# Reordering the SBUF tensors of a hypergraph layer so that matmul operands sit 64 bytes apart modulo 512

### What is the reference?

```python
def hypergraph_conv(x, adj, W, b):
    H = (adj != 0).astype(x.dtype)
    w = adj.reshape(N, -1)[:, :C]                 # first row of adj
    xw = jnp.einsum('ncd,hd->nch', x, W)
    Dn = jnp.einsum('nce,ne->nc', H, w)
    Dn = jnp.where(Dn > 0, 1.0 / Dn, 0.0)
    Be = H.sum(axis=1)
    Be = jnp.where(Be > 0, 1.0 / Be, 0.0)
    m = Be[:, :, None] * jnp.einsum('nce,nch->neh', H, xw)
    return Dn[:, :, None] * jnp.einsum('nce,neh->nch', H, m) + b

h = jax.nn.relu(hypergraph_conv(x, adj, W1, b1))
h = layer_norm(h, gamma, beta)
y = hypergraph_conv(h, adj, W2, b2) + x
out = layernorm(x + y)
```

### What was edited?

The declarations of the SBUF tensors are put in another order, and three unused fillers (96, 64 and 64 bytes) are placed among them. First come the moving operands (w1, w2, hb, y), then after 64 bytes the stationary ones (a, ht, p, r_hi and r_lo), then after another 64 bytes x_hi, x_lo, r and h; large tensors of other engines and small ones follow. `hb_hi` gets rows of 512 elements in place of 258, of which the same 258 are used. By the change's description the stationary and the moving operand of every group of matmuls then differ by 64 bytes modulo 512. The program of every engine is otherwise as it was.

```diff
         ident = sb("ident", [P, P])
         ident_b = sb("ident_b", [P, P], BF16)
+        eps = sb("eps", [P, 1])
+        fill0 = sb("fill0", [P, 24])
+        w1_hi = sb("w1_hi", [P, DT, DH], F32R)
+        w1_lo = sb("w1_lo", [P, DT, DH], F32R)
+        w2_hi = sb("w2_hi", [P, HT_, DO], F32R)
+        w2_lo = sb("w2_lo", [P, HT_, DO], F32R)
+        hb_hi = sb("hb_hi", [P, ET, 2 * C], F32R)
+        hb_lo = sb("hb_lo", [P, ET, C], F32R)
+        y_hi = sb("y_hi", [P, CT, DO], F32R)
+        y_lo = sb("y_lo", [P, CT, DO], F32R)
+        fill64 = sb("fill64", [P, 16])
+        a_hi = [sb(f"a_hi{j}", [P, CT, C], F32R) for j in range(2)]
+        a_lo = [sb(f"a_lo{j}", [P, CT, C], F32R) for j in range(2)]
+        ht = sb("ht", [P, ET, C], F32R)
+        p_hi = sb("p_hi", [P, DT, C], F32R)
+        p_lo = sb("p_lo", [P, DT, C], F32R)
+        r_hi = sb("r_hi", [P, HT_, C], F32R)
+        r_lo = sb("r_lo", [P, HT_, C], F32R)
+        fill128 = sb("fill128", [P, 16])
+        x_hi = sb("x_hi", [P, CT, DI], F32R)
+        x_lo = sb("x_lo", [P, CT, DI], F32R)
+        r = sb("r", [P, CT, DH])
+        h = sb("h", [P, CT, C], BF16)
...
-        hb_hi = sb("hb_hi", [P, ET, C + 2], F32R)
-        hb_lo = sb("hb_lo", [P, ET, C], F32R)
...
-                        pe.matmul(aps[:, t, 0:C + 2], ht[:, k, at], hb_hi[:, k, :], start=(k == 0),
+                        pe.matmul(aps[:, t, 0:C + 2], ht[:, k, at], hb_hi[:, k, 0:C + 2], start=(k == 0),
                                   stop=False)
```

More of the change, by code:

```diff
@@ L68, in hypergraph_resnorm_kernel @@
         ident_b = sb("ident_b", [P, P], BF16)
+        eps = sb("eps", [P, 1])
[21 more added lines that the diff above has]
+        h = sb("h", [P, CT, C], BF16)
+        x_in = [sb(f"x_in{j}", [P, CT, DI]) for j in range(2)]
+        adj_in = [sb(f"adj_in{j}", [P, CT, C]) for j in range(2)]
+        res = [sb(f"res{j}", [P, CT, DO]) for j in range(2)]
+        t_sb = [sb(f"t_sb{j}", [P, CT, DO]) for j in range(2)]
+        out_sb = [sb(f"out_sb{j}", [P, CT, DO]) for j in range(2)]
+        x2 = sb("x2", [P, CT, DO])
+        v = sb("v", [P, CT, DH])
+        y = sb("y", [P, CT, DO])
+        b1_all = sb("b1_all", [P, DH])
+        b2_all = sb("b2_all", [P, DO])
+        beta_w2 = sb("beta_w2", [P, DO])
         ones = sb("ones", [P, P])
-        eps = sb("eps", [P, 1])
+        edge_w = sb("edge_w", [P, ET, N, 2], F32R)
         w1_in = sb("w1_in", [P, HT_, DI])
@@ L75, in hypergraph_resnorm_kernel @@
         wrow_in = sb("wrow_in", [N, C])
[L76 to L80, removed]
         w2_g = sb("w2_g", [P, OT, DH])
+        w2_c = sb("w2_c", [P, OT, DH])
+        w2_b = sb("w2_b", [P, OT, DH])
+        beta_rep = sb("beta_rep", [P, OT, P])
         w2_part = sb("w2_part", [P, OT, DH // SUMS])
@@ L84, in hypergraph_resnorm_kernel @@
         w2_shift = sb("w2_shift", [P, OT])
-        w2_c = sb("w2_c", [P, OT, DH])
-        w2_b = sb("w2_b", [P, OT, DH])
         beta_col = sb("beta_col", [P, OT])
[L88 to L94, removed]
-        adj_in = [sb(f"adj_in{j}", [P, CT, C]) for j in range(2)]
[L96 to L105, removed]
         edge_n = sb("edge_n", [P, ET])
@@ L110, in hypergraph_resnorm_kernel @@
         edge_inv_lo = sb("edge_inv_lo", [P, ET])
-        hb_hi = sb("hb_hi", [P, ET, C + 2], F32R)
-        hb_lo = sb("hb_lo", [P, ET, C], F32R)
+        node_inv = [sb(f"node_inv{j}", [P, CT]) for j in range(2)]
         node_w = sb("node_w", [P, CT])
@@ L115, in hypergraph_resnorm_kernel @@
         node_r = sb("node_r", [P, CT])
[L116 to L122, removed]
         st = sb("st", [P, 2 * CT, 6])
@@ L132, in hypergraph_resnorm_kernel @@
         spare = sb("spare", [P, 3])
[L133 to L137, removed]
         zr = [bank(f"zr{k}", [P, 512]) for k in range(2)]
```

### Where does the old version spend its time?

How to read it: one execution, slowest core, us unless ns; L and a number is a source line. 1 busy time by engine, 2 the same in 40 slices (tenths; PEclk the granted TensorE clock), 3 DMA queues, 4 the chain that set the end, 5 groups by cost and what they waited for, 6 DMA issues and landing times.

```text
span 358.6 us, 10695 instructions
## 1 busy us (share of the span) xinstructions
PE 341.0 (95%) x2964; PEld 337.6 (94%) x2964; DVE 319.6 (89%) x1082; ACT 245.1 (68%) x588; POOL 217.8 (61%) x268
## 2 busy tenths in 40 slices
PE   2889999999999999999999999999999999999982
PEld 2779999999999999999999999999999999999971
DVE  4899889999999999999999999999999999999984
ACT  3476566777767767776676777667677776767644
POOL 3766756655676565567657555765665577566430
PEclk9999999999999999999999999999999999999998
DMA  7522221231223112133311212222122222210002
GB/s 243 156 60 62 58 90 63 58 91 59 88 88 88 58 58 88 58 88 88 88 61 56 88 62 84 88 88 65 56 84 70 76 88 88 58 53 6 29 32 88
DMA packets 15262, 27.33 MB, mean 76 GB/s; under 512 B 1649, under 2 KB 2321, under 8 KB 15249
## 3 DMA queue, kind: packets, MB, share of 16 engines
q1 hardware_dynamic: 15248, 27.17, 24.7%
HBM read 18.78 MB, written 8.39 MB: 76 GB/s over the span
## 4 chain that ended last, share of the span: by engine, by line
PE 91%; DVE 5%; ACT 2%; issue 1%; DMA 1%; ACTq 0%; DVEq 0%
PE zr L390 16%; PE ys L416 16%; PE aps L372 9%; PE ys L421 8%; PE zr L395 8%; PE qs L433 8%; PE zr L404 7%; PE aps L355 4%; PE aps L357 4%; PE aps L377 4%; PE qs L438 4%; PE ts L341 2%; DMA adj_in<-in_adj_dram 1%; DVE r_lo L639 1%; DVE hb_lo L719 0%
## 5 line engine op out<-in xcount | busy, mean ns | idle before, releaser
L965 POOL TENSOR_TENSOR hb_hi<-ht,edge_inv 128x512 fp32r<-128x512 f32 x32 | 33.5, 1046 | 75.4 <-DVE edge_inv L706 75.4
L390 PE MATMUL zr<-w_hi,p_hi 128*128 128x256 f32 x256 | 64.9, 278 | 0.8 <-ACT p_hi L872 0.8
L390 PE MATMUL zr<-w_lo,p_hi 128*128 128x256 f32 x256 | 64.8, 277 | 0.0
L988 POOL TENSOR_TENSOR x_lo<-x_in,x_hi 128x512 fp32r<-128x512 f32 x32 | 41.4, 1292 | 36.1 <-ACT x_hi L884 36.1
L416 PE MATMUL ys<-w_hi,r_hi 128*128 128x256 f32 x256 | 62.4, 278 | 0.5 <-ACT r_hi L855 0.5
L416 PE MATMUL ys<-w_lo,r_hi 128*128 128x256 f32 x256 | 62.2, 278 | 0.0
L844 ACT CAST y_hi<-y 128x256 fp32r<-128x256 f32 x64 | 26.0, 407 | 52.0 <-DVE y L658 52.0
L850 ACT ACTIVATE r<-v 128x512 f32<-128x512 f32 x64 | 40.3, 630 | 26.5 <-DVE v L557 26.4
L958 POOL TENSOR_TENSOR y_lo<-y,y_hi 128x256 fp32r<-128x256 f32 x64 | 47.3, 739 | 14.9 <-ACT y_hi L844 13.6
L563 DVE BATCH_NORM_STATS2 st<-r 128x6 f32<-128x512 f32 x64 | 44.2, 691 | 9.9 <-ACT r L850 9.7
L557 DVE SCALAR_TENSOR_TENSOR v<-zr,node_inv,b_all 128x512 f32<-128x512 f32 x64 | 47.6, 745 | 3.2 <-PE zr L395 1.2
(11 more groups left out here) (89 smaller groups left out, 1005.3 us busy)
## 6 DMA issues: line engine op xcount, KB each, us to landing
adj_in<-in_adj_dram SPq DMA_DIRECT2D x32, 256.0 KB, 2.7
x_in<-in_x_dram SPq DMA_DIRECT2D x32, 256.0 KB, 2.6
out_dram<-out_sb SPq DMA_DIRECT2D x32, 256.0 KB, 2.0
w_in<-in_L_gnn_W_dram SPq DMA_DIRECT2D x2, 512.0 KB, 5.5
gamma_all<-in_L_gnn_gamma_dram SPq DMA_DIRECT2D x1, 256.0 KB, 6.0
b_all<-in_L_gnn_b_dram SPq DMA_DIRECT2D x1, 256.0 KB, 8.5
beta_all<-in_L_gnn_beta_dram SPq DMA_DIRECT2D x1, 256.0 KB, 8.7
b_all<-in_L_gnn_b_dram SPq DMA_DIRECT2D x1, 128.0 KB, 7.6
```

Source lines behind the costliest of these rows:

```text
L390: pe.matmul(z_ps[t][:, cols], p_hi[:, k, at], w[:, k, cols], start=(k == 0 and w is w1_hi), stop=False)
L988: pool.tensor_tensor(x_lo[:, :, :], x_in[j % 2][:, :, :], x_hi[:, :, :].bitcast(F32), ALU.subtract).then_inc(x_lo_done, 1)
```

### How long did it take before?

| | before |
|---|---|
| measured time, median of 3 | 361.54 us (361.2 to 361.62) |
| profiled execution: own time | 360.41 us |
| profiled execution: span | 358.6 us |
| mean granted TensorE clock | 0.997 |
| TensorE matmul busy | 341.0 us (95%), 2964 matmuls |
| TensorE weight load busy | 337.6 us (94%) |
| VectorE busy | 319.6 us (89%) |
| ScalarE busy | 245.1 us (68%) |
| GpSimd busy | 217.8 us (61%) |

### What happened to the run time?

Change in run time: +0.22%.

The changed kernel takes 362.02 us (median of 22 runs, 360.92 to 363.55) where the kernel before takes 361.39 us (median of 22, 360.43 to 361.88): a ratio of 1.0022 with a 95% interval of 1.0012 to 1.0032. It is a fifth of a per cent slower: inside the range that was forecast, but on the other side of the old time than the 359.4 us expected.

A forecast was written before the change was run, and what follows sets the result against it. TensorE was taken to bound the kernel; 0.26 us a pair over 16 pairs gave 4.2 us, a ceiling of 357.3 us, and half of it, 2.1 us, the forecast of 359.4 us. Range 356.8 to 362.8 us.

The forecast's parts named there:

- TensorE bounds the kernel: Whole kernel: the chain that ended last lies on TensorE for 91% of the span, so its matmul pace counts.
- If operand offsets cause the excess over 113.3 ns, a pair of slots gives back 0.26 us: Gains per pair: projection 0.10, hidden layer 0.04, last aggregation 0.02, building the operator 0.10 us; over 16 pairs 4.2 us.
- I take half, 2.1 us: Over 16 pairs, half of the 4.2 us ceiling, since part of the projection's excess must follow something else.
- The way to the other side: Hidden layer and fast projection fall to 117.5 ns at the new offset, costing 4.2 us, 365.7 us; chance of slower 0.22.
- should not show: Moved tiles of VectorE, ScalarE and GpSimd don't affect the time, as these engines are hidden behind TensorE; no size given.

### Why was the prediction wrong?

**The cause.** With a distance of 64 bytes modulo 512 between stationary and moving operand, a run of matmuls goes in one of two rhythms, 113.3 or about 117.8 ns a product of 256 columns, and keeps the one it has from group to group for as long as the coming weight load also lies 64 bytes from the operand that is still streaming. The change made that true of the borders from projection to hidden layer and from there to the aggregation of y, but not of the one from the aggregation of x to the projection, and at that one the rhythm turns over. So slots alternate between 60 slow products in a row (projection 2.83, hidden layer 2.83, aggregation of y 1.41 us) and 60 fast ones (2.74, 2.72, 1.36). Before, the hidden layer had come near the fast pace in every slot (2.73 and 2.76 us); that is the main loss, 0.06 us a pair. A pair of slots takes 20.87 us in place of 20.82; over the 24 slots compared in the traces, that is 0.64 us more, which is the size of the measured difference of 0.63 us.

What shows it: call a border between two groups odd where the coming weight load doesn't lie 64 bytes from the streaming operand. With the odd border moved in front of the aggregation of y (w1 and w2 at 64, p and r's parts at 128), and no difference inside a group changed, the projection and the hidden layer shared one rhythm and the aggregation of y had the other one (2.83, 2.83, 1.38; then 2.72, 2.72, 1.41 us). With only the projection's tensors moved, by 288 or by 128 bytes, a slot has two odd borders, whose turns cancel, and all slots were alike, 10.41 us each in one kernel and 10.49 in another, where one and three odd borders gave alternating slots. And with the new order of tensors but the old places of TensorE's operands modulo 512, the kernel took 361.26 us, 0.9994 of the kernel before, with its stage times back to 0.01 us.

**"TensorE bounds the kernel": right.** It is busy through the whole 250 us looked at in both kernels, without a wait.

**"If operand offsets cause the excess over 113.3 ns, a pair of slots gives back 0.26 us": this is the step that failed.** It takes for granted that at the new offset every product goes at 113.3 ns. The condition was right: with every operand at one place modulo 512 the products of projection, hidden layer and aggregation of y took 120.0 ns and the kernel 371.34 us. The conclusion was wrong: the excess doesn't go away at 64 bytes, since the slow rhythm exists there too. Of the 0.26 us, the hidden layer lost 0.06 where 0.04 was to be gained, projection and aggregation of y lost 0.02 each where 0.10 and 0.02 were to be gained, and building A gained only 0.02 of 0.10. The aggregation of x, which the sum left out, gained 0.02.

**"I take half, 2.1 us": wrong too, and for a wrong reason.** Nothing in the profile gave that half. It rested on the two paces of the projection, 2.82 and 2.72 us on the same addresses, coming from "what other engines or transfers do at that time, or where the instructions lie". The runs speak against that: with the other engines' tensors in their new places and TensorE's operands at the old ones modulo 512, the projection showed 2.82 and 2.72 us in turn as ever, and with two odd borders in a slot the alternation stopped though loop, buffers and transfers stayed. In the changed kernel a group on unchanged addresses has two paces because the group in front hands it two different rhythms. That this also holds for the kernel before is an inference: there the aggregation of x in front takes 1.49 us in both kinds of slot. Its trace held a hint, though: all 24 products of the slow projection were slow, evenly, and in every second slot of the loop.

**The way to the other side** was named: hidden layer and fast projection slowing to 117.5 ns, which would end at 365.7 us. Part of it happened: the hidden layer slowed to 117.8 ns, but in every second slot only, and went at 113.3 ns in the others, while the projection stayed as it was to 0.02 us a pair. That is why the loss is 0.6 us and not 4.

**That the new places of the other engines' tensors "should not show": right.** With those in the new order and TensorE's operands back at their old places modulo 512, the kernel took 361.26 us, as before.

The Trainium skill, "TensorE: Matmul & The Clock Gate", section "Step-by-step: what each phase is for", says that loading the next tile's weights takes no read bandwidth in SBUF from the running matmul. Here the distance between the two addresses alone took the pace from 113.3 or 117.8 to 120.0 ns at the same granted clock, which that sentence gives no reason to expect. The weight loads, which overlap the running products, lengthen as the pace falls. The rows of the hidden layer's loads with `w_hi` and `p_hi`, in a slow and in a fast slot of the changed kernel and with every operand at one place (busy us, mean ns of one, idle us before):

```profile
L400 PEld LDWEIGHTS zr<-w_hi,p_hi 128*128 128x128 f32 x8 | 1.5, 190 | 0.0
```

```profile
L400 PEld LDWEIGHTS zr<-w_hi,p_hi 128*128 128x128 f32 x8 | 1.5, 188 | 0.0
```

```profile
L393 PEld LDWEIGHTS zr<-w_hi,p_hi 128*128 128x128 f32 x8 | 1.5, 192 | 0.0
```

That fits two reads that hinder each other, 188, 190 and 192 ns at 113.3, 117.8 and 120.0 ns a product, but longer loads could as well follow from the slower pace, and no trace shows the reads, so this cause is not shown. Nor is why a jump turns the rhythm over, or how building A and the transposes hand it on to the next slot.

### What carries over to other kernels?

When TensorE issues without a gap, read the pace of one product from start to start, per stage and per slot: a pace that is even within a stage but differs between slots in a fixed order can be a rhythm handed on from the stage before, and need not be noise of the neighbours. Don't put all stationary and moving operands of such fp32r products at the same place modulo 512 (here 120.0 ns a product in place of 113.3 to 117.8). Beyond that, aligning all pairs alike isn't an improvement in itself, as it also lets a slow rhythm live on from group to group; the places at the borders between groups have to be tried and timed together.

### What did the hardware show that was not expected?

- Products of 256 fp32r columns showed three steady paces in kernels that differ in addresses alone: 113.3 and about 117.8 ns in turn with 64 bytes between the operands, 120.0 ns with none, at a granted clock of 1.00 (2.4 GHz) throughout. The Trainium skill, "TensorE: Matmul & The Clock Gate", section "Wait — 56ns, not 53.3ns?", gives columns divided by 2.4 GHz plus about 2.5 ns for products back to back, which for 256 columns is an estimate of 109.2 ns; no product of 256 columns here went at that pace in a steady run.
- A rhythm survives a change of tensors, of PSUM tile and of stage, and even 8 products of 256 and 258 columns and 12 transposes: in the kernels with one odd border, a slot that ends with the aggregation of y slow (1.41 us) is followed by an aggregation of x that is slow (1.50 us against 1.46). The building of A in between doesn't show the rhythm itself: it takes 0.95 and 0.94 us.
- Where the distance at a border was 0, 128, 288, 352 or 448 bytes, the rhythm turned over there; only 64 kept it, in kernels whose groups are all at 64. Other distances were not tried. In the kernel before, with groups at 64, 192, 320 and 352, the hidden layer found the fast pace within a few products whichever rhythm the projection had (2.73 and 2.76 us), which this rule doesn't explain.
